# Moving the attention output bias bo from a PE product to a POOL addition on the transposed x1

## The chip, the cores and the metric

One Trainium2 chip, eight cores, the same program on each. Every core computes the first layers for all 32 batches (a batch normalisation later needs the statistics of all of them) and the later layers for its own 4 batches; the input is rolled so that these are always the first four. There is no exchange between cores. The time is device microseconds of the slowest core. Engines: PE is TensorE, DVE is VectorE, ACT is ScalarE, POOL is GpSimd, SP is SyncE, which issues the loads here.

## What is computed

Four graph layers run one after the other on x of shape 32 x 256 x 128 with one 256 x 256 adjacency matrix. The change is in the first layer, cut here to what matters:

```python
h  = relu(_layernorm((L_norm @ x) @ Wc + bc, g1, be1))
x1 = h + x
q, k, v = (x1 @ Wq), (x1 @ Wk), (x1 @ Wv)           # 4 heads of 32
attn = softmax(where(adjacency > 0, q @ k.T / sqrt(32), -1e9))
o  = (attn @ v) @ Wo + bo
x2 = _layernorm(x1 + o, g2, be2)                     # x1 + o is what wo leaves in PSUM
m  = gelu(x2 @ W1 + b1) @ W2 + b2
x  = _layernorm(x + _layernorm(x2 + m, g3, be3))     # then layers 2 to 4
```

bo is a vector of 128 values, one per feature, added to every node.

## The kernel before, in words

A setup squares a matrix fifteen times on PE to find the largest eigenvalue, and prepares weights and masks on DVE. Then the main loop takes the 32 batches through the first layer and the first products of the second. After it come the batch normalisation, the third layer and the LSTM of the fourth, for the core's own batches.

The main loop is written out by hand. Each engine has a list of steps in `ORDER_A`, each step with an offset; the loop variable i goes up by two, and step (name, off) works on batch i + off. So one pass does every step for two batches, an even and an odd one, and the batches of one pass are at different stages. Engines work through their own list in order. Between engines there are only semaphores: a step waits until its inputs are counted, and for the buffer that it writes to be free. The `LATE` table puts a few setup products into the first passes.

The steps that matter here, with the lines of the profile:

- PE: qk (L884, L885) makes q and k from x1T; S (L898) makes the scores of four heads, and waits until ACT has copied the previous batch's transposed exponentials; P0 to P3 (L907) transpose the exponentials; PV; wo; x2t (L854); w1; w2 (L966, L968).
- wo: for each half of 128 nodes it turns x1T back into node order (L937), adds bo by a bf16 product of a matrix of ones with bo16 (L938), and adds oT times Wo in fp32 (L939, two passes). All three accumulate in the bank `Ob`. bo16 holds bo split into three bf16 parts on rows 0, 32 and 64, so that the product with ones gives their sum; DVE makes it in the setup (L1156 to L1160).
- ACT: S0 to S3 are the exponentials (L638), P0 to P3 the copies to PTs (L651), x1t makes r1T by relu with scale and bias (L616), gelu has a table switch on either side, and R, v, qk, agg and l1 are copies.
- DVE: S0 to S3 add the mask and take the maximum (L1279); st2 (L1230, L1233) takes the statistics of `Ob`; n2 (L1239) normalises it after POOL's rs2.
- POOL: x1 adds r1T and the loaded xT into x1T (L512), one of four buffers; rs1 is a power (L505); rs2, rs3 and rs4 are an addition and a power (L494, L495) each; xb3 (L526) and xn (L543) prepare later tiles.

The order of POOL in one pass is: rs3, rs4, xn, rs1 (odd batch), xb3, rs4, xn, x1 (even batch b), rs1 (b+2), rs2 (b-3), rs2 (b-2), rs3, x1 (odd batch), xb3. On DVE n2 of an odd batch is followed at once by S1 and S3.

Of the kernel before, what the change touches and what calls it, by code (L numbers as in the profile page):

```python
# [16 lines left out]
P = 128  # L17
# [3 lines left out]
N = 256  # L21
J = N // P
D = 128
# [4 lines left out]
KEPT = 4  # L28
# [17 lines left out]
ALU = mybir.AluOpType  # L46
ACT = mybir.ActivationFunctionType
F32 = mybir.dt.float32
BF16 = mybir.dt.bfloat16
# [1 line left out]
AX_XY = mybir.AxisListType.XY  # L51


ROWS = ["L0_gnn_bc", "L0_gnn_bo", "L0_gnn_g3", "L0_gnn_be3", "L2_gnn_bo", "L3_gnn_bg1"]

COLS = {"L0_gnn_b1": HC, "L1_gnn_b1": HC, "L1_gnn_g1": HC, "L1_gnn_be1": HC, "L1_gnn_b2": 1, "L1_gnn_g2": 1,
        "L1_gnn_be2": 1, "L2_gnn_bq": 1, "L2_gnn_bk": 1, "L2_gnn_bv": 1, "L3_gnn_bg0": 1,
        "L3_gnn_bih": SKIP * GATES, "L3_gnn_bhh": SKIP * GATES,
        "L0_gnn_g1": 1, "L0_gnn_be1": 1, "L0_gnn_g2": 1, "L0_gnn_be2": 1, "L0_gnn_b2": 1}

SQUARES = ["L0_gnn_Wc", "L0_gnn_Wq", "L0_gnn_Wk", "L0_gnn_Wv", "L0_gnn_Wo", "L2_gnn_Wq", "L2_gnn_Wk",
           "L2_gnn_WvT", "L2_gnn_Wo", "L3_gnn_Wg0", "L3_gnn_Wg1"]
# [28 lines left out]

LATE = {
# [15 lines left out]
def wait(eng, s, v):  # L108

    if v > 0:  # L110
        eng.wait_ge(s, v)


def in_order(engine):

    order = ORDER_A[engine]
    offs = [off for _, off in order]
    lowest, highest = min(offs), max(offs)
    steps = [(name, i + off) for i in range(-highest - highest % 2, B - lowest, 2)
             for name, off in order if 0 <= i + off < B]  # L120
    for step, follower in FIRST.get(engine, []):
        if step in steps:
            steps.remove(step)
        steps.insert(steps.index(follower), step)
    return steps
# [18 lines left out]
class Chain:  # L144
# [13 lines left out]
    def link(self, ins):  # L158

        self(ins)  # L160
        self.sync()


def bodies(engine, steps, inserted=(), turn=None):

    turns = iter(range(sum(inserted.values()) if inserted else 0))
    for name, b in in_order(engine):
        for _ in range(inserted[name, b] if (name, b) in inserted else 0):
            turn(next(turns))
        steps[name](b, b % 2)  # L170


def build(nc, t, out):

    with ExitStack() as ctx:
        def sb(name, shape, dt=F32, scope=ctx):
            return scope.enter_context(nc.sbuf_tensor(name, shape, dt))

        def sem(name):
            return ctx.enter_context(nc.semaphore(name))  # L180

        def sems(prefix, names):
            return {k: sem(f"{prefix}_{k}") for k in names}
# [9 lines left out]
        ident = sb("ident", [P, P])  # L193
        ones = sb("ones", [P, P])

        rows = sb("rows", [P, len(ROWS) * D + 2])
        row = {n: rows[:, i * D:(i + 1) * D] for i, n in enumerate(ROWS)}
        scal = rows[:, len(ROWS) * D:]
        cols = sb("cols", [P, sum(COLS.values())])
        at = [sum(list(COLS.values())[:i]) for i in range(len(COLS))]  # L200
        col = {n: cols[:, a:a + k] for a, (n, k) in zip(at, COLS.items())}
# [4 lines left out]
        W2, V2 = (m.rearrange("p (c n) -> p c n", c=HC) for m in (W2, V2))  # L206
        b1g = sb("b1g", [P, HC])
        shift2 = sb("shift2", [P, 1])
        ones16 = sb("ones16", [P, P], BF16)
        bo16 = sb("bo16", [P, D], BF16)  # L210
        split = sb("split", [P, D], BF16)
        cmean = sb("cmean", [P, 2])
        cs = sb("cs", [P, 1])
        Wvo = sb("Wvo", [P, D])
# [44 lines left out]
        sa = ExitStack()  # L259
# [12 lines left out]
        def tiles(name, dt=F32):  # L272
            return sb(name, [P, J, D], dt, scope=sa)
        u1, z1, u4 = ([tiles(f"{k}_{i}") for i in range(2)] for k in ["u1", "z1", "u4"])
        sq1 = tiles("sq1")
        r1T = [sb(f"r1T{i}", [P, N], scope=sa) for i in range(2)]
        x1T = [sb(f"x1T{i}", [P, N], scope=sa) for i in range(KEPT)]
        QK = [sb(f"QK{i}", [P, 2, N], scope=sa) for i in range(2)]
        V = [tiles(f"V{i}") for i in range(2)]
        nmax = sb("nmax", [P, HEADS, J], scope=sa)  # L280
# [8 lines left out]
        n3, xb3 = tiles("n3"), tiles("xb3")  # L289
# [36 lines left out]
        s_adj, s_const, s_eye = sem("s_adj"), sem("s_const"), sem("s_eye")  # L326
# [18 lines left out]
        act_PT = [sem(f"act_PT{h}") for h in range(HEADS)]  # L345
        dve = sems("dve", ["e2", "st1", "z1", "rinv", "oT", "st2", "n2", "st3", "t4", "u4", "st4", "bnH"])
        dve_max = [sem(f"dve_max{h}") for h in range(HEADS)]
        pool = sems("pool", ["rs1", "x1", "rs2", "rs3", "xb3", "xn", "rs4", "save"])

        bnorm, MV_H, RS_H, SC_H, MV_O, RS_O, SC_O = sem("bnorm"), 1, 2, 3, 4, 5, 6  # L350
        B_ = sems("B", ["aff", "ev"])
# [11 lines left out]

        UNITS = [(p, st) for p in range(1, SKIP + 1) for st in range(p)]
        NU, NF = len(UNITS), sum(st > 0 for _, st in UNITS)

        def later_steps(u):
            return sum(st > 0 for _, st in UNITS[:u])
# [93 lines left out]
        def _(g):  # L462
# [3 lines left out]
            g.memset(nhalf[:], -0.5).then_inc(s_eye, 1)  # L466
            g.memset(eps[:], EPS).then_inc(s_eye, 1)
            g.memset(minus[:], -1.0).then_inc(s_eye, 1)
            g.memset(ones16[:], 1.0).then_inc(s_eye, 1)
            g.memset(bo16[:], 0.0).then_inc(s_eye, 1)  # L470
            g.wait_ge(s_eye, 8)
            g.affine_select(out=ident[:], in_=ident[:], compare_op=ALU.not_equal, fill=1.0, base=0,
                            pattern=[[-1, P]], channel_multiplier=1).then_inc(s_eye, 1)
            g.affine_select(out=eye2[:], in_=eye2[:], compare_op=ALU.not_equal, fill=1.0, base=0,
# [22 lines left out]
            def rstd(k, stats_done, b, done):  # L497
                g.wait_ge(stats_done, b + 1)
                root(rs[k][:], mv[k][:, :, 1], ve[k][:], J).then_inc(done, 1)
# [7 lines left out]
            def x1(b, par):  # L507
# [3 lines left out]
                wait(g, pe["wo"], b + 1 - KEPT)  # L511
                g.tensor_tensor(x1T[b % KEPT][:], r1T[par][:], Tring[:, b % (2 * RING)], ALU.add).then_inc(pool["x1"], 1)  # L512

            def rs2(b, par):
                wait(g, dve["n2"], b)
                rstd(1, dve["st2"], b, pool["rs2"])
# [19 lines left out]
            def pxn(b, par):  # L536
# [9 lines left out]
                if b < OWN:  # L546
                    g.wait_ge(pool["xn"], b + 1)
                    chain.sync()
                    g.tensor_scalar(X[:, b, :, :], Xn[par][:], 1.0, 0.0, ALU.mult, ALU.add).then_inc(pool["save"], 1)

            bodies("POOL", {"rs1": rs1, "x1": x1, "rs2": rs2, "rs3": rs3, "xb3": pxb3, "rs4": rs4, "xn": pxn},
                   LATE["POOL"],
                   lambda i: less_product(EARLY + i))

# [204 lines left out]

        @block.tensor  # L760
        def _(pt):
            pt.wait_ge(s_eye, 10)

            def turn_matrix(bk, m):
                for c in range(J):
# [53 lines left out]
            for k in range(SQUARINGS):  # L819
# [10 lines left out]
                for m in range(J):  # L830
                    bk = (Sb, Pb)[k % 2][m]
                    for c in range(J):
                        mm = pt.matmul(bk[:, 0:N], src[:, c, m * P:(m + 1) * P], src[:, c, :],
                                       start=(c == 0), stop=(c == J - 1))
# [97 lines left out]
            def wo(b, par):  # L932

                pt.wait_ge(dve["oT"], b + 1)
                for j in range(J):
                    o = Ob[:, j * P:(j + 1) * P]
                    pt.transpose(o, x1T[b % KEPT][:, j * P:(j + 1) * P], ident[:])  # L937
                    pt.matmul(o, ones16[:], bo16[:], start=False, stop=False, skip_group_check=True)  # L938
                    mm = pt.matmul(o, oT[:, j * P:(j + 1) * P], w["L0_gnn_Wo"][:], start=False, stop=True,  # L939
                                   skip_group_check=True)  # L940
                mm.then_inc(pe["wo"], 1)
# [35 lines left out]
            def l1(b, par):  # L977
                pt.wait_ge(act["agg"], b + 1)
                wait_bank(wb_before[par], WB_FREED, "l1", b)
                for c in range(HC):  # L980
                    mm = pt.matmul(Wb[par][:, c * N:(c + 1) * N], V1[:, c * P:(c + 1) * P], aggT[par][:],  # L981
                                   start=True, stop=True)
                mm.then_inc(pe["l1"], 1)

            steps = {"x1t": x1t, "qk": qk, "v": v, "S": S, "PV": PV, "wo": wo, "x2t": x2t, "w1": w1,
                     "w2": w2, "agg": agg, "l1": l1}
            for h in range(HEADS):
# [115 lines left out]
        def _(d):  # L1103
            chain = Chain(d, dchain)
            link = chain.link
# [4 lines left out]
            link(d.tensor_tensor(Sym[:], A_nat[:], A_T[:], ALU.add))  # L1110
            link(d.tensor_reduce(deg[:, 0:J], Sym[:], AX_X, ALU.add, apply_absolute_value=True))
            link(d.tensor_reduce(part[:, 0, 0:1], deg[:, 0:J], AX_X, ALU.max))
            d.wait_ge(s_eye, 10)

            d.tensor_scalar(prod[:, 0, 0:P], ident[:], part[:, 0, 0:1], None, ALU.mult).then_inc(s_part, 1)
            chain(d.tensor_scalar(Pw[1][:], eye2[:], 0.5, None, ALU.mult))
# [27 lines left out]
            def masks():  # L1144
                d.wait_ge(s_const, 16 * NLOADS)
                chain(d.tensor_scalar(BvSpread[:], ones[:], col["L2_gnn_bv"][:, 0:1], None, ALU.mult))
                chain(d.tensor_scalar(w["L0_gnn_Wq"][:], w["L0_gnn_Wq"][:], HD ** -0.5, None, ALU.mult))
                chain(d.tensor_scalar(w["L2_gnn_Wq"][:], w["L2_gnn_Wq"][:], D ** -0.5, None, ALU.mult))
                chain(d.tensor_scalar(col["L2_gnn_bq"][:], col["L2_gnn_bq"][:], D ** -0.5, None, ALU.mult))
                chain(d.tensor_tensor(bl[:], col["L3_gnn_bih"][:], col["L3_gnn_bhh"][:], ALU.add))  # L1150
                chain(d.tensor_tensor(shift2[:], col["L0_gnn_be2"][:], col["L0_gnn_b2"][:], ALU.add))

                bo = row["L0_gnn_bo"]
                for part_ in range(3):
                    line = slice(32 * part_, 32 * part_ + 1)
                    link(d.tensor_copy(bo16[line, :], bo[line, :]))  # L1156
                    for rest in range(32 * (part_ + 1), 96, 32):
                        line_ = slice(rest, rest + 1)
                        link(d.tensor_copy(split[line_, :], bo[line_, :]))
                        link(d.tensor_tensor(bo[line_, :], bo[line_, :], split[line_, :], ALU.subtract))  # L1160
                chain(d.tensor_scalar(MaskBias[:], A_nat[:], 0.0, MASKED, ALU.is_le, ALU.mult))
                link(d.tensor_scalar(ScoreBias[:], A_nat[:], 0.0, MASKED, ALU.is_equal, ALU.mult))
                link(d.scalar_tensor_tensor(ScoreBias[:], A_nat[:], scal[:, 0:1], ScoreBias[:], ALU.mult, ALU.add))
# [27 lines left out]

            degrees()
            masks()
            chain.sync()
            others = [(normalised_adjacency, refinement), (scaled_transpose,), (transposed_refinement,)]
# [317 lines left out]
```

## Time and profile before

| | us |
|---|---|
| three runs | 630.83, 671.85, 631.85 |
| median | 631.85 |
| the profiled execution, own time | 631.68 |
| its span (core 0, the slowest; the others 625.6 to 628.4) | 629.8 |

| engine | busy us of 629.8 | share | instructions |
|---|---|---|---|
| PE | 566.6 | 90% | 4438 |
| ACT | 435.4 | 69% | 1195 |
| DVE | 414.9 | 66% | 1694 |
| POOL | 230.6 | 37% | 451 |

The setup takes about the first 65 us, the main loop lasts to about 480. Busy time says how much work an engine has, not what it waits for: an engine that is busy nearly always may still be late because of another. The granted TensorE clock, on average, is 0.964 of full speed on core 0, and 1.00 in the steady part of the main loop.

### The profile page before, as it was taken

How to read it: one execution, taken by the hardware profiler on the slowest of the kernel's cores; microseconds unless marked ns; L12 is line 12 of the kernel's file. 1: busy time of each engine (PE TensorE's matmuls, PEld its weight loads, DVE VectorE, ACT ScalarE, POOL GpSimd, SP SyncE). 2: the span in 40 equal slices, each digit the busy share in tenths (PEclk: the TensorE clock that was granted, in tenths of full speed). 3: DMA queues.
4: the chain of work that ended last, by engine and by line, in shares of the span. 5: the costliest groups of instructions: out<-in, count | busy, mean ns of one | idle time of the engine just before them, and what ended most of it. 6: DMA issues, size and time to landing. Idle time of an engine off the chain costs nothing.

```text
span 629.8 us, 14023 instructions; the slowest of 8 cores (625.6 to 629.8 us)
## 1 busy us (share of the span) xinstructions
PE 566.6 (90%) x4438; PEld 450.9 (72%) x4438; DVE 414.9 (66%) x1694; ACT 435.4 (69%) x1195; POOL 230.6 (37%) x451
## 2 busy tenths in 40 slices
PE   4999799889999999999999999999864985989993
PEld 3899788767877777877878778777653433876883
DVE  5521534788889889889888888877853345743435
ACT  1443376979989889989989989989732933537552
POOL 1321433274464465355355446335442004020001
PEclk9999899999999999999999999999987896989987
DMA  8930000011011011011011011000000000000001
GB/s 252 322 101 0 2 2 2 3 35 35 2 36 35 2 35 34 3 35 36 2 35 35 2 35 36 2 2 2 2 1 1 0 1 1 1 0 1 1 2 33
DMA packets 14008, 18.28 MB, mean 29 GB/s; under 512 B 880, under 2 KB 10864, under 8 KB 13296
## 3 DMA queue, kind: packets, MB, share of 16 engines
q1 hardware_dynamic: 13936, 17.40, 9.1%
q8 instruction: 36, 0.59, 0.4%
q14 instruction: 36, 0.29, 0.2%
HBM read 16.87 MB, written 0.52 MB: 28 GB/s over the span
## 4 chain that ended last, share of the span: by engine, by line
PE 59%; DVE 8%; ACT 3%; issue 3%; POOL 2%; POOLq 0%; DVEq 0%; ACTq 0%
PE bank L907 7%; PE bank L1078 6%; PE bank L862 6%; PE bank L997 5%; PE bank L898 4%; PE bank L981 4%; PE bank L957 4%; PE bank L968 4%; PE bank L927 3%; PE bank L854 3%; PE bank L849 2%; PE bank L939 2%; PE bank L922 2%; PE bank L884 2%; PE bank L885 2%
## 5 line engine op out<-in xcount | busy, mean ns | idle before, releaser
L638 ACT ACTIVATE Ex<-bank,nmax 128x256 f32<-128x256 f32 x256 | 119.0, 478 | 43.2 <-DVE nmax L1279 43.2
L1279 DVE CUSTOM_DVE_ANT_0 bank<-bank,MaskBias 128x256 f32<-128x256 f32 x256 | 100.8, 450 | 21.2 <-PE bank L898 21.1
L494 POOL TENSOR_TENSOR ve<-mv,eps 128x2 f32<-128x2 f32 x104 | 22.6, 217 | 164.8 <-DVE mv L1233 163.6
L495 POOL TENSOR_TENSOR rs<-ve,nhalf 128x2 f32<-128x2 f32 x104 | 72.8, 700 | 8.1
L907 PE MATMUL bank<-ident,Ex 128*128 128x128 f32 x512 | 72.6, 275 | 1.6 <-ACT Ex L638 1.3
L651 ACT ACTIVATE PTs<-bank 128x512 f32<-128x512 f32 x128 | 66.6, 628 | 0.7 <-POOL Hall L482 0.7
L907 PEld LDWEIGHTS bank<-ident,Ex 128*128 128x128 f32 x512 | 58.5, 141 | 6.6 <-ACT Ex L638 5.2
L638 ACT ACTIVATION_READ_ACCUMULATOR Ex<-bank,nmax 128x1 f32 x256 | 53.6, 209 | 0.0
L1230 DVE BATCH_NORM_STATS2 bn<-bank 128x6 f32<-128x128 f32 x128 | 31.6, 288 | 18.8 <-PE bank L939 9.3
L482 POOL TENSOR_TENSOR Hall<-rows,Yt 128x512 f32<-128x512 f32 x16 | 20.8, 1302 | 58.6 <-ACT Yt L588 58.6
L862 PE MATMUL bank<-AhT,Xn 128*128 128x256 f32 x128 | 37.9, 420 | 4.2 <-POOL Xn L543 4.1
L898 PE MATMUL bank<-QK 32*128 32x256 f32 x512 | 36.7, 398 | 5.4 <-ACT PTs L651 5.1
L1078 PE MATMUL bank<-Hall,Wih 128*128 128x128 f32 (+3 forms) x144 | 38.1, 417 | 2.8 <-DVE Hall L1457 2.7
L968 PE MATMUL bank<-weights,hT 128*128 128x128 f32 x256 | 37.3, 275 | 0.0
L898 PEld LDWEIGHTS bank<-QK 32*128 32x128 f32 x512 | 24.5, 184 | 16.9 <-issue 16.7
L997 PE MATMUL bank<-Hall,weights 128*128 128x512 f32 x64 | 30.1, 635 | 7.0 <-ACT Hall L698 7.0
L1279 DVE DVE_READ_ACCUMULATOR2_ANT nmax<- 128x1 f32 x256 | 35.8, 140 | 0.0
L862 PEld LDWEIGHTS bank<-AhT,Xn 128*128 128x128 f32 x128 | 22.8, 197 | 17.7 <-issue 10.4
L1078 PEld LDWEIGHTS bank<-Hall,Wih 128*128 128x128 f32 x144 | 27.8, 202 | 10.0 <-DVE Hall L1457 4.9
L1239 DVE TENSOR_SCALAR n<-bank,mv,rs 128x128 f32<-128x128 f32 x64 | 23.2, 403 | 16.8 <-POOL rs L495 16.8
L957 PE MATMUL bank<-x2T,weights 128*128 128x256 f32 x128 | 34.1, 393 | 0.0
L981 PE MATMUL bank<-aggT,weights 128*128 128x256 f32 x128 | 33.7, 388 | 0.4 <-DVE n L1319 0.4
(239 smaller groups left out, 1395.1 us busy)
## 6 DMA issues: line engine op xcount, KB each, us to landing
Tring<-in_xT SPq DMA_DIRECT2D x16, 256.0 KB, 3.0
Xring<-in_x SPq DMA_DIRECT2D x16, 256.0 KB, 3.4
Hall<-in_xT SPq DMA_DIRECT2D x1, 2048.0 KB, 19.1
weights<-in_weights SPq DMA_DIRECT2D x1, 1152.0 KB, 10.6
Hall<-in_xT SPq DMA_DIRECT2D x1, 1024.0 KB, 12.9
Wih<-in_L_gnn_WihT SPq DMA_DIRECT2D x1, 1024.0 KB, 20.8
Whh<-in_L_gnn_WhhT SPq DMA_DIRECT2D x1, 1024.0 KB, 23.0
Hall<-in_xT SPq DMA_DIRECT2D x1, 768.0 KB, 8.2
```

Of the source, the lines that this page charges most:

```text
L495: return g.tensor_tensor(out_, tmp, nhalf[:, 0:n_], ALU.pow)
L638: e = a.activation(Ex[h][:, j, :], Hd[h][:, j * N:(j + 1) * N], ACT.Exp, scale=-1.0, bias=nmax[:, h, j:j + 1], accum_out=rsum[par][:, h, j ...
L651: a.activation(PTs[par][:, :, h, :], Hd[h][:].rearrange("p (k n) -> p k n", k=J), ACT.Copy)\
L862: mm = pt.matmul(bk[:, 0:N], lhs[:, c, :], rhs[:, c, :], start=(c == 0), stop=(c == J - 1))
L898: mm = pt.matmul(Hd[h][:, j * N:(j + 1) * N], heads[:, 0, j * P:(j + 1) * P], heads[:, 1, :], start=True, stop=True)
L907: mm = pt.transpose(Hd[h][:, k * N + j * P:k * N + (j + 1) * P], Ex[h][:, j, k * P:(k + 1) * P], ident[:])
L957: mm = pt.matmul(Wb[par][:, c * N:(c + 1) * N], W1[:, c * P:(c + 1) * P], x2T[b % (2 * KEPT)][:], start=True, stop=True)
L968: mm = pt.matmul(Wb[par][:, j * P:(j + 1) * P], hT[b % KEPT][:, c, j * P:(j + 1) * P], W2[:, c, :], start=False, stop=(c == HC - 1), skip_ ...
L981: mm = pt.matmul(Wb[par][:, c * N:(c + 1) * N], V1[:, c * P:(c + 1) * P], aggT[par][:], start=True, stop=True)
L997: mm = pt.matmul(bank[par][:], V2[:, k, :], H[k].rearrange("p (c n) -> p c n", c=NCH)[:, c, :], start=(k == 0), stop=(k == HC - 1))
L1078: return pt.matmul(shaped(bank[4 * s + gi], p), wt[:, p - 1, gi, :], rhs, start=start, stop=stop)
L1279: e = d.tensor_tensor_reduce(o, o, MaskBias[:, j, :], -1.0, LARGEST, ALU.add, ALU.min, nmax[:, h, j:j + 1])
```

## The change

- `L0_gnn_bo` moves from the bias rows (broadcast to all partitions) to the bias columns (one value per partition).
- The tiles ones16, bo16 and split go, with two memsets on POOL and nine small operations on DVE in the setup. Four tiles x1bT come.
- POOL gets a step x1b in its order, right behind each x1: it waits for x1's semaphore and writes x1bT = x1T + bo, with bo as a per-partition scalar.
- PE's wo waits for x1b, turns x1bT back in place of x1T, and has no bf16 product.

```diff
     "POOL": [("rs3", -7), ("rs4", -8), ("xn", -8), ("rs1", -1), ("xb3", -6), ("rs4", -7), ("xn", -7),
-        ("x1", -2), ("rs1", 0), ("rs2", -5), ("rs2", -4), ("rs3", -6), ("x1", -1), ("xb3", -5)],
+        ("x1", -2), ("x1b", -2), ("rs1", 0), ("rs2", -5), ("rs2", -4), ("rs3", -6), ("x1", -1), ("x1b", -1), ("xb3", -5)],
...
-            g.memset(ones16[:], 1.0).then_inc(s_eye, 1)
-            g.memset(bo16[:], 0.0).then_inc(s_eye, 1)
-            g.wait_ge(s_eye, 8)
+            g.wait_ge(s_eye, 6)
...
+            def x1b(b, par):
+
+                g.wait_ge(pool["x1"], b + 1)
+                g.tensor_scalar(x1bT[b % KEPT][:], x1T[b % KEPT][:], col["L0_gnn_bo"][:, 0:1], None, ALU.add)\
+                 .then_inc(pool["x1b"], 1)
...
             def wo(b, par):

                 pt.wait_ge(dve["oT"], b + 1)
+                pt.wait_ge(pool["x1b"], b + 1)
                 for j in range(J):
                     o = Ob[:, j * P:(j + 1) * P]
-                    pt.transpose(o, x1T[b % KEPT][:, j * P:(j + 1) * P], ident[:])
-                    pt.matmul(o, ones16[:], bo16[:], start=False, stop=False, skip_group_check=True)
+                    pt.transpose(o, x1bT[b % KEPT][:, j * P:(j + 1) * P], ident[:])
                     mm = pt.matmul(o, oT[:, j * P:(j + 1) * P], w["L0_gnn_Wo"][:], start=False, stop=True,
                                    skip_group_check=True)
                 mm.then_inc(pe["wo"], 1)
...
-                bo = row["L0_gnn_bo"]
-                for part_ in range(3):
-                    line = slice(32 * part_, 32 * part_ + 1)
-                    link(d.tensor_copy(bo16[line, :], bo[line, :]))
-                    for rest in range(32 * (part_ + 1), 96, 32):
-                        line_ = slice(rest, rest + 1)
-                        link(d.tensor_copy(split[line_, :], bo[line_, :]))
-                        link(d.tensor_tensor(bo[line_, :], bo[line_, :], split[line_, :], ALU.subtract))
```

## Rows read from the trace of the kernel before

**Rows 1.** Busy time by stretch: us, PE, PEld, DVE, ACT, POOL, clock, DMA.

```profile
200.00:300.00 100.00, 98.28 (x929) 77.43 (x926) 84.57 (x383) 87.58 (x263) 52.32 (x107) 1.00 0.09 28
```

**Rows 2.** Waits, 150 to 430 us: waiter, releaser, us in total, times, longest.

```profile
PE bank L898 <- ACT PTs L651: 2.9, 12, 0.2
...
ACT Ex L638 <- DVE nmax L1279: 31.5, 24, 1.7
...
DVE n L1239 <- POOL rs L495: 11.6, 12, 1.2
```

**Rows 3.** Timeline of PE, 246 to 272: start, duration, operation, idle before.

```profile
246.41 1.15 PE L898 MATMUL bank<-QK 32*128 32x256 f32 x16 [0.24 <-ACT PTs L651]
...
255.65 1.15 PE L898 MATMUL bank<-QK 32*128 32x256 f32 x16
...
269.57 1.15 PE L898 MATMUL bank<-QK 32*128 32x256 f32 x16 [0.24 <-ACT PTs L651]
```

**Rows 4.** Timeline of ACT, the same stretch.

```profile
248.52 0.47 ACT L638 ACTIVATE Ex<-bank,nmax 128x256 f32<-128x256 f32 x1 [1.23 <-DVE nmax L1279]
...
257.84 0.47 ACT L638 ACTIVATE Ex<-bank,nmax 128x256 f32<-128x256 f32 x1 [1.36 <-DVE nmax L1279]
```

**Rows 5.** Timeline of POOL, the same stretch: x1, rs1, rs2.

```profile
253.64 0.81 POOL L512 TENSOR_TENSOR x1T<-r1T,Tring 128x256 f32<-128x256 f32 x1 [0.38 <-ACT r1T L616]
254.41 0.70 POOL L505 TENSOR_TENSOR rs<-ve,nhalf 128x2 f32<-128x2 f32 x1
255.13 0.28 POOL L494 TENSOR_TENSOR ve<-mv,eps 128x2 f32<-128x2 f32 x1
255.49 0.70 POOL L495 TENSOR_TENSOR rs<-ve,nhalf 128x2 f32<-128x2 f32 x1
```

**Rows 6.** Timeline of DVE, the same stretch: S1, n2, S1.

```profile
247.61 0.43 DVE L1279 CUSTOM_DVE_ANT_0 bank<-bank,MaskBias 128x256 f32<-128x256 f32 x1 [0.39 <-PE bank L898]
...
256.30 0.73 DVE L1239 TENSOR_SCALAR n<-bank,mv,rs 128x128 f32<-128x128 f32 x2 [0.94 <-POOL rs L495]
256.94 0.42 DVE L1279 CUSTOM_DVE_ANT_0 bank<-bank,MaskBias 128x256 f32<-128x256 f32 x1
```

**Rows 7.** Chain that ended last, same stretch: one half of wo, four passes of w2.

```profile
253.29 0.11 PE bank L937
253.40 0.06 PE bank L938
253.46 0.28 PE bank L939 x2
...
264.06 0.45 PE bank L968 x4
```

**Rows 8.** The same chain at the end of the loop: the last wo.

```profile
458.03 0.06 PE bank L938
```

**Rows 9.** Timeline of DVE in the setup: bo's first and last step, the next wait.

```profile
17.05 0.21 DVE L1156 CAST bo<-rows 1x128 bf16<-1x128 f32 x1
...
20.31 0.22 DVE L1156 CAST bo<-rows 1x128 bf16<-1x128 f32 x1
...
26.11 0.69 DVE L1133 CUSTOM_DVE_ANT_0 prod<-Pw,eye 128x512 f32<-128x512 f32 x1 [4.00 <-ACT Pw L602]
```

**Rows 10.** POOL's operations by line and shape: busy us, mean ns, idle before.

```profile
L543 POOL TENSOR_SCALAR Xn<-u,nmu,rs 128x128 f32<-128x128 f32 x64 | 28.5, 455 | 3.3
...
L549 POOL TENSOR_SCALAR X<-Xn 128x256 f32<-128x256 f32 x4 | 1.6, 408 | 0.4
```

**Rows 11.** Timeline of POOL: xb3 behind the odd batch's x1.

```profile
267.97 0.73 POOL L526 TENSOR_TENSOR xb<-Xring,rows 128x256 f32<-128x256 f32 x1 [0.55 <-DVE u L1330]
```

**Rows 12.** Timeline of POOL: an even batch's x1, early and last, and rs2.

```profile
114.56 0.81 POOL L512 TENSOR_TENSOR x1T<-r1T,Tring 128x256 f32<-128x256 f32 x1 [7.30 <-ACT r1T L616]
...
415.87 0.80 POOL L512 TENSOR_TENSOR x1T<-r1T,Tring 128x256 f32<-128x256 f32 x1 [0.40 <-ACT r1T L616]
417.37 0.20 POOL L494 TENSOR_TENSOR ve<-mv,eps 128x2 f32<-128x2 f32 x1 [0.69 <-DVE mv L1233]
```

More of the change, by code:

```diff
@@ L51 @@
 AX_XY = mybir.AxisListType.XY
-ROWS = ["L0_gnn_bc", "L0_gnn_bo", "L0_gnn_g3", "L0_gnn_be3", "L2_gnn_bo", "L3_gnn_bg1"]
+ROWS = ["L0_gnn_bc", "L0_gnn_g3", "L0_gnn_be3", "L2_gnn_bo", "L3_gnn_bg1"]
 COLS = {"L0_gnn_b1": HC, "L1_gnn_b1": HC, "L1_gnn_g1": HC, "L1_gnn_be1": HC, "L1_gnn_b2": 1, "L1_gnn_g2": 1,
@@ L58 @@
         "L3_gnn_bih": SKIP * GATES, "L3_gnn_bhh": SKIP * GATES,
-        "L0_gnn_g1": 1, "L0_gnn_be1": 1, "L0_gnn_g2": 1, "L0_gnn_be2": 1, "L0_gnn_b2": 1}
+        "L0_gnn_g1": 1, "L0_gnn_be1": 1, "L0_gnn_g2": 1, "L0_gnn_be2": 1, "L0_gnn_b2": 1, "L0_gnn_bo": 1}
 SQUARES = ["L0_gnn_Wc", "L0_gnn_Wq", "L0_gnn_Wk", "L0_gnn_Wv", "L0_gnn_Wo", "L2_gnn_Wq", "L2_gnn_Wk",
@@ L208, in build @@
         shift2 = sb("shift2", [P, 1])
-        ones16 = sb("ones16", [P, P], BF16)
-        bo16 = sb("bo16", [P, D], BF16)
-        split = sb("split", [P, D], BF16)
         cmean = sb("cmean", [P, 2])
@@ L276, in build @@
         r1T = [sb(f"r1T{i}", [P, N], scope=sa) for i in range(2)]
-        x1T = [sb(f"x1T{i}", [P, N], scope=sa) for i in range(KEPT)]
+        x1T, x1bT = ([sb(f"{k}{i}", [P, N], scope=sa) for i in range(KEPT)] for k in ("x1T", "x1bT"))
         QK = [sb(f"QK{i}", [P, 2, N], scope=sa) for i in range(2)]
@@ L347, in build @@
         dve_max = [sem(f"dve_max{h}") for h in range(HEADS)]
-        pool = sems("pool", ["rs1", "x1", "rs2", "rs3", "xb3", "xn", "rs4", "save"])
+        pool = sems("pool", ["rs1", "x1", "x1b", "rs2", "rs3", "xb3", "xn", "rs4", "save"])
         bnorm, MV_H, RS_H, SC_H, MV_O, RS_O, SC_O = sem("bnorm"), 1, 2, 3, 4, 5, 6
@@ L549, in pxn @@
                     g.tensor_scalar(X[:, b, :, :], Xn[par][:], 1.0, 0.0, ALU.mult, ALU.add).then_inc(pool["save"], 1)
-            bodies("POOL", {"rs1": rs1, "x1": x1, "rs2": rs2, "rs3": rs3, "xb3": pxb3, "rs4": rs4, "xn": pxn},
+            bodies("POOL", {"rs1": rs1, "x1": x1, "x1b": x1b, "rs2": rs2, "rs3": rs3, "xb3": pxb3, "rs4": rs4, "xn": pxn},
                    LATE["POOL"],
@@ L761, in _ @@
         def _(pt):
-            pt.wait_ge(s_eye, 10)
+            pt.wait_ge(s_eye, 8)
             def turn_matrix(bk, m):
@@ L1112, in _ @@
             link(d.tensor_reduce(part[:, 0, 0:1], deg[:, 0:J], AX_X, ALU.max))
-            d.wait_ge(s_eye, 10)
+            d.wait_ge(s_eye, 8)
             d.tensor_scalar(prod[:, 0, 0:P], ident[:], part[:, 0, 0:1], None, ALU.mult).then_inc(s_part, 1)
```

## The prediction

> **What bounds the kernel now.** I went from the share of busy time to the waits, and from there to the order of time in one pair of batches. The windows view [rows 1] gives PE 98.28 us of work in 100 us of the steady stretch, ACT 87.58, DVE 84.57, POOL 52.32. By that PE looks like the bound, and the change takes work from PE. The waits [rows 2] speak against reading it so: in 280 us (12 pairs of batches) PE stands 12 times, once a pair, before S (L898) for ACT's last copy PTs (L651); ACT stands 24 times, twice a pair, for DVE's maximum (L1279), and for nothing else; DVE stands 12 times for POOL's rs (L495) ahead of n2. Small waits that come back once in every pair are the marks of a ring, and a ring sets the period however busy PE is.
>
> The timeline of one pair closes it. An even batch's S starts at 246.41 on PE and the next even batch's at 269.57 [rows 3]: the period is 23.16 us. In between:
> - ACT waits 1.23 us for the maximum, starts its exponentials at 248.52, and runs on without a further wait into r1T [rows 2, 4].
> - POOL waits 0.38 for r1T, does x1 of an even batch b at 253.64, rs1(b+2) at 254.41, the two steps of rs2(b-3) at 255.13 and 255.49 [rows 5].
> - DVE, after 0.94 us of waiting for rs2, does n2(b-3) at 256.30; next in its written order is S1(b-1), at 256.94 [rows 6].
> - ACT, after 1.36 us of waiting, starts that batch's exponentials at 257.84 [rows 4] and, by the waits [rows 2], doesn't wait again before the next pair: its own queue (exponentials, two table switches, gelu, copies) is the length of this half.
> - PE's S at 269.57 has waited 0.24 for the copy that ends that queue [rows 3].
>
> So POOL's short row of x1, rs1, rs2 stands in the ring, between two stretches of ACT. PE's other limit on DVE's S1 is close but not last: in the even half DVE starts S1 at 247.61, 1.20 us after PE's S began, and waited for it [rows 3, 6]; 1.20 after the odd batch's S at 255.65 is 256.85, 0.09 before n2 lets S1 go.
>
> **What is removed.** wo loses 64 bf16 products (two a batch, L938). On the chain of one wo half the transpose takes 0.11, the bf16 product 0.06 and the two passes of the fp32 product 0.28 [rows 7], 0.45 together. Four fp32 passes of the same width in w2 take 0.45 [rows 7], 0.11 each, so without the bf16 product the half should be 3 x 0.11 = 0.33. The gain is 0.11 a half, 0.22 a batch, 7.0 us over 32 batches if every one of them were on the path. The TensorE page of the Trainium skill (TensorE: Matmul & The Clock Gate, section "Wait — 56ns, not 53.3ns?") gives 55.6 ns from start to start for a bf16 product of this width at full clock; by it the 64 products would be 3.6 us instead. The row is dearer, as the fp32 passes behind the product are spread as well, so I keep 0.11.
>
> Where does it go? In the half with ACT's long queue, wo shortens PE's way to an S that waits 0.24 for ACT already: the wait becomes 0.46. In the other half wo(b-3) lies ahead of qk(b), which needs x1(b), done at 253.64 + 0.81 = 254.45 [rows 5]; PE would reach it sooner and wait. DVE gets st2's input 0.22 sooner, but POOL isn't free for rs2 before 255.11 (rs1's 254.41 + 0.70). So I count nothing in the steady pairs. At the drain the last batch's wo is on the chain itself [rows 8], which is worth 0.2 us; of the ramp I claim nothing.
>
> In the setup DVE loses nine small operations on one row each, done by 20.5; afterwards it sits 4.00 us idle ahead of 26.11 for ACT's squaring [rows 9]. That wait covers them: nothing. Were it gone, they would be worth the 3.5 us between 17.0 and 20.5. POOL's two memsets and the moved bias row (one row less broadcast, one column more) come before the same wait: nothing.
>
> **What is added.** x1b on POOL, 32 times, 128x256 fp32 plus a per-partition bias, right behind x1 and ahead of rs1 and rs2. No such instruction is in the trace. Nearest below is L549, the same size and form with constants: 408 ns. Nearest above is L543, 128x128 with two per-partition operands: 455 ns [rows 10]; were all of that per element, 256 elements would take 0.91. A 128-element L549 lies between 204 and 408, so two such operands cost 0.05 to 0.25 and one costs 0.02 to 0.13. That gives 0.43 to 0.53; I take 0.48, nearer to L549 as size and operation count are its own, with 0.41 and 0.90 as ends. A gain is excluded: an instruction more in an in-order queue frees nothing.
>
> x1b also waits for x1's own semaphore. Between rs2's two steps such a wait on the engine's own result leaves 0.08 us (255.13 + 0.28 = 255.41, to 255.49), while rs1 now follows x1 with no gap [rows 5]. So with d for x1b's own duration the row shifts by d + 0.08 = 0.56 us (ends 0.49 and 0.98). Queued behind it on POOL are rs1(b+2), whose user z1 stands behind n2 and S1 in DVE's order, and rs2(b-3), whose user n2 waits already. n2 holds back S1(b-1) on DVE, S1 holds ACT, ACT's full queue holds the next S. I find no slack: POOL is free for rs2 at 255.11 and starts it at 255.13.
>
> For an odd batch, x1b comes ahead of xb3, which begins at 267.97 after 0.55 us of idleness [rows 11]. 0.08 + 0.48 = 0.56 fits, give or take 0.01; at 0.90 it would run 0.4 over, against the 0.39 that DVE waits for PE ahead of the even S1 [rows 6]. Were that idle time gone, each would cost its 0.56 like the others, 16 x 0.56 = 9 us more at most.
>
> How often? x1 of an even batch comes at 114.56 in the first pair in this order and at 415.87 in the last [rows 12]; at 23.16 us each that is 14. In the last there is no rs1 behind it, and rs2's first step waits 0.69 us for DVE until 417.37 [rows 12]: 416.67 + 0.56 = 417.23, so x1b is hidden there. 13 remain. PE's new wait for x1b ahead of wo costs nothing: by the written orders wo(b) comes three batches behind x1(b), so the wait is met long before PE reaches it and holds nothing queued behind it.
>
> **The sum.** 13 x 0.56 = 7.3, less 0.2 at the drain: +7.1 us. The profiled execution took 631.68 us (span 629.8 and 1.9 around it), against a median of 631.85, so I leave the difference of 0.2 out: 631.7 + 7.1 = 638.8. With x1b at 0.41: 13 x 0.49 - 0.2 = 6.2, 637.9. At 0.90: 13 x 0.98 - 0.2 = 12.5, 644.2.
>
> **Rivals.**
> - PE is the bound, and its saving counts: 631.7 - 7.0 = 624.7, x1b hidden in POOL's idle half. For it: PE's 98% [rows 1], and the mere 0.24 us a pair that PE waits. It decides if ACT's queue can contract, that is if its entries are late because of PE. Against: ACT has no wait for PE in 12 pairs [rows 2]. Faster, but not by 2%. Chance 0.1. By the 55.6 ns of the Trainium skill's TensorE page it would be 628.1.
> - Nothing moves: x1b is hidden because rs2 has to wait for DVE's st2 anyhow, as it does at 417.37. For it: rs2 starts 1.50 us after x1 there and 1.49 us after it in the regular pair, so DVE and POOL are ready together. Against: a tie has no room for another 0.56, and wo's cut brings st2 0.22 forward, which leaves more of it bare. It would need DVE's S1 to have other cover. 631.5, from 630.5 to 632.5. Chance 0.15.
> - x1b is dearer than any row: POOL works through a per-partition operand at more than L543's rate, or is held by DVE's traffic, so that a pair grows by over 1.0 us; from there the kernel is slower by more than 2%: 13 x 1.0 - 0.2 = 12.8, 644.5 and up. Against: the largest of POOL's operations on this size, with two streams to read, is x1's own 0.81 [rows 5]. Chance 0.08.
>
> **How the numbers follow.** The forecast has 0.67 and its own range is 637.9 to 644.2. 2% (12.6 us) is about what a measurement of this kernel can tell from no change, so the forecast counts as within 2%, though with a sign. The range runs from 630.5, to take in the case that nothing moves, to 644.2, the dear end of x1b; the faster case and the dearest are left out, 0.18. Within 2%: 0.67 + 0.15 + 0.1 less a little at each end, 0.90; slower 0.08; faster 0.02.
>
> **What would show it.** In the changed kernel the period from even S to even S should be 23.7 us, not 23.16; PE's wait before the even S should grow to about 0.5, and a wait for x1T should appear or grow at qk; DVE's wait ahead of n2 should grow from 0.94 to about 1.5, S1(b-1) following at once; x1b should take 0.48 and the next rs1 start 0.56 later behind x1. A period of 22.7 would show PE the bound; an ACT with new gaps inside its queue would show that I drew the ring wrongly. The prediction falls most easily on x1b's duration, and on DVE finding S1 ready ahead of n2 in a way that I don't see, since its order is fixed.

## The result, and the profile after

The changed kernel takes 642.18 us (641.95 to 642.6) against 631.5, a ratio of 1.0173 with a 95% interval of 1.0153 to 1.0193: slower by 10.7 us, 10.9 by the ratio, and so by less than 2%. Forecast were 638.8, with 630.5 to 644.2 as the range. The ratios, here and below, leave out executions in a second, slower state, such as the one of 671.85 us among the four of the kernel before.

The added time lies in the loop. On core 0 the first S starts at 79.36 before and at 79.57 after; the last at 440.52 and 452.99. The loop between them grew from 361.16 to 373.42 us, by 12.3; on the other cores it grew by 11.4 to 12.3. What follows the loop was 2.0 us shorter on core 0 and 1.0 to 1.9 shorter on five others, but 1.0 and 3.8 longer on cores 6 and 5. That stretch varies by such amounts from execution to execution, along with the granted clock (0.95 to 0.97 among the runs below), so I compare kernels by the length of the loop first and by the ratio second.

The windows view of the changed kernel over 100 us, with the columns of [rows 1]; this and the rows down to the experiments are of core 6, its slowest:

```profile
200.00:300.00 100.00, 93.93 (x862) 73.19 (x860) 82.57 (x368) 85.08 (x248) 58.02 (x111) 1.00 0.09 25
```

PE, ACT and DVE all do less in the same time, POOL alone does more: 58.02 us against 52.32. The waits of the changed kernel between 150 and 430 us:

```profile
PE bank L855 <- ACT aggT L679: 6.6, 11, 0.6
PE bank L899 <- ACT PTs L652: 2.9, 12, 0.2
...
ACT Ex L639 <- DVE nmax L1272: 40.1, 23, 2.7
...
DVE n L1232 <- POOL rs L490: 23.3, 12, 2.5
```

Against [rows 2], DVE's wait for POOL's rs has doubled, from 11.6 to 23.3 us in 12 pairs, and ACT's wait for DVE has grown from 31.5 to 40.1. The added time passes from POOL over DVE to ACT. PE's wait ahead of S has stayed at 0.24 a time; PE now loses 0.6 a pair to ACT elsewhere.

One pair in the order of time. PE, the S of an even batch, an odd one and the next even one, with qk and the step behind P3 in between:

```profile
250.52 1.15 PE L899 MATMUL bank<-QK 32*128 32x256 f32 x16 [0.24 <-ACT PTs L652]
...
257.91 0.60 PE L908 MATMUL bank<-ident,Ex 128*128 128x128 f32 x4
258.61 0.70 PE L885 MATMUL bank<-x1T,weights 128*128 128x256 f32 x2
...
259.76 1.15 PE L899 MATMUL bank<-QK 32*128 32x256 f32 x16
...
274.59 1.15 PE L899 MATMUL bank<-QK 32*128 32x256 f32 x16 [0.24 <-ACT PTs L652]
```

The period is 24.07 us where [rows 3] give 23.16. From the even S to the odd one it is 9.24 in both kernels; the 0.91 lies between the odd S and the next even one, 14.83 against 13.92. POOL in that pair, at the even batch's x1 and behind the odd batch's:

```profile
248.18 1.03 POOL L512 TENSOR_SCALAR x1bT<-x1T,cols 128x256 f32<-128x256 f32 x1
249.18 0.73 POOL L527 TENSOR_TENSOR xb<-Xring,rows 128x256 f32<-128x256 f32 x1
...
257.75 0.80 POOL L507 TENSOR_TENSOR x1T<-r1T,Tring 128x256 f32<-128x256 f32 x1 [0.39 <-ACT r1T L617]
258.66 0.93 POOL L512 TENSOR_SCALAR x1bT<-x1T,cols 128x256 f32<-128x256 f32 x1
259.55 0.72 POOL L500 TENSOR_TENSOR rs<-ve,nhalf 128x2 f32<-128x2 f32 x1
260.24 0.20 POOL L489 TENSOR_TENSOR ve<-mv,eps 128x2 f32<-128x2 f32 x1
260.52 0.69 POOL L490 TENSOR_TENSOR rs<-ve,nhalf 128x2 f32<-128x2 f32 x1
```

x1b takes 0.93 us for an even batch and 1.03 for an odd one. rs1 starts 1.80 us after x1, against 0.77 in [rows 5]. rs2's first step takes 0.20 with 0.28 to the next, where before it took 0.28 with 0.36, so 0.91 us of the shift is left at n2. DVE and ACT behind it:

```profile
261.32 0.73 DVE L1232 TENSOR_SCALAR n<-bank,mv,rs 128x128 f32<-128x128 f32 x2 [1.92 <-POOL rs L490]
261.97 0.42 DVE L1272 CUSTOM_DVE_ANT_0 bank<-bank,MaskBias 128x256 f32<-128x256 f32 x1
```

```profile
262.86 0.47 ACT L639 ACTIVATE Ex<-bank,nmax 128x256 f32<-128x256 f32 x1 [2.27 <-DVE nmax L1272]
```

0.94 became 1.92 at n2 [rows 6], 1.36 became 2.27 at ACT [rows 4]. 13 pairs at 0.91 are 11.8 of the loop's 12.3 us; the rest is mainly in two early pairs, which grew by 1.3 each.

### The profile page after: what moved, and what is told of

Same layout as the page of the kernel before. It is cut to its first block, busy times and chain, and to the rows that moved or that the text cites. A ratio compares the mean times of both kernels' runs of the same rounds, so it can differ in the third digit from the quotient of the medians.

```text
span 640.4 us, 13948 instructions; the slowest of 8 cores (637.3 to 640.4 us)
## 1 busy us (share of the span) xinstructions
PE 561.4 (88%) x4374; PEld 444.5 (69%) x4374; DVE 415.1 (65%) x1685; ACT 435.4 (68%) x1195; POOL 260.3 (41%) x481
## 4 chain that ended last, share of the span: by engine, by line
PE 32%; ACT 16%; issue 11%; DVE 9%; POOL 7%; POOLq 0%; DVEq 0%; ACTq 0%
ACT Ex L639 9%; PE bank L1079 6%; PE bank L998 5%; PE bank L908 4%; PE bank L969 3%; PE bank L899 2%; PE bank L982 2%; PE bank L863 2%; POOL rs L490 2%; POOL x1T L507 2%; ACT hT L670 1%; POOL rs L500 1%; DVE bank L1272 1%; DVE bn L1223 1%; PE bank L855 1%
## 5 line engine op out<-in xcount | busy, mean ns | idle before, releaser
L639 ACT ACTIVATE Ex<-bank,nmax 128x256 f32<-128x256 f32 x256 | 119.0, 477 | 55.6 <-DVE nmax L1272 55.6
## 6 DMA issues: line engine op xcount, KB each, us to landing
weights<-in_weights SPq DMA_DIRECT2D x1, 1152.0 KB, 12.3
```

Of the source, the lines that this page charges most:

```text
L639: e = a.activation(Ex[h][:, j, :], Hd[h][:, j * N:(j + 1) * N], ACT.Exp, scale=-1.0, bias=nmax[:, h, j:j + 1], accum_out=rsum[par][:, h, j ...
```

## Experiments

Eight kernels, in two groups. Loop is the time from the first S to the last on core 0; period is the median time from even S to even S there; the ratio is to the kernel before, run on the same chip, and a dash stands where none was taken. Over the cores the loop of one kernel differs by up to 1.2 us, so smaller differences between kernels are read on the same core only.

| kernel | loop us | period us | ratio (95%) |
|---|---|---|---|
| before | 361.16 | 23.17 | 1 |
| changed | 373.42 | 24.07 | 1.0173 (1.0153 to 1.0193) |
| even x1b behind rs2 | 360.0 | 23.09 | 0.9990 (0.9973 to 1.0007) |
| x1b alone, PE as before | 373.5 | 24.11 | 1.0209 (1.0177 to 1.0242) |
| cut on PE alone | 359.9 | 23.09 | 0.9990 (0.9952 to 1.0027) |
| x1b with a constant | 367.3 | 23.68 | 1.0096 (1.0074 to 1.0118) |
| prices in POOL's idle time | 360.1 | 23.10 | – |
| x1b as a broadcast sum | 370.4 | 23.90 | 1.0125 (1.0110 to 1.0141) |
| broadcast sum, even one behind rs2 | 359.6 | 23.06 | 0.9984 (0.9966 to 1.0003) |
| even behind rs2, odd x1b twice | 370.7 | 23.86 | – |

**Even x1b behind rs2.**

```diff
-        ("x1", -2), ("x1b", -2), ("rs1", 0), ("rs2", -5), ("rs2", -4), ...
+        ("x1", -2), ("rs1", 0), ("rs2", -5), ("x1b", -2), ("rs2", -4), ...
```

> The changed kernel with one step moved: in POOL's order the x1b of an even batch stands behind rs2(b-3) in place of ahead of rs1(b+2), where POOL has some 8 us of idle time; the x1b of an odd batch stays where it is. Theory (x1b costs only as it stands ahead of rs1 and rs2 in a ring of POOL, DVE and ACT; the cut on PE is worth nothing): the period from even S to even S goes back from 24.07 to 23.16 us or a little under, time 630.5 to 632, the kernel before to within 0.2%. Rival A (x1b costs by POOL's total work or by what it takes from DVE, wherever it stands): 640 to 642. Rival B (PE's cut is worth its 7 us once x1b is out of the way): 624 to 626.

Not a single operation is taken away, and the loop is back at 360.0 us. POOL does the same x1b, now ahead of 7 us of idleness (core 0):

```profile
253.00 0.69 POOL L490 TENSOR_TENSOR rs<-ve,nhalf 128x2 f32<-128x2 f32 x1
253.68 0.92 POOL L512 TENSOR_SCALAR x1bT<-x1T,cols 128x256 f32<-128x256 f32 x1
261.73 0.27 POOL L489 TENSOR_TENSOR ve<-mv,eps 128x2 f32<-128x2 f32 x1 [7.13 <-DVE mv L1226]
```

So x1b costs by its place. Both rivals fall: POOL's work costs nothing there, and PE's cut doesn't bring 7 us once x1b is out of the way. The odd x1b stayed ahead of xb3, and the loop is within 0.1 us of the one without any x1b: it is covered.

**x1b alone.** The kernel before, with this and the step in POOL's order; nobody reads x1bT:

```diff
+            def x1b(b, par):
+                g.wait_ge(pool["x1"], b + 1)
+                g.tensor_scalar(x1bT[b % KEPT][:], x1T[b % KEPT][:], col["L0_gnn_be2"][:, 0:1], None, ALU.add)\
+                 .then_inc(pool["x1b"], 1)
```

> The kernel before plus only the added half: POOL does an x1b behind each x1 at the places of the changed kernel, with another per-partition column as its operand, and nobody reads its result; PE keeps the bf16 product. Theory: the whole loss is POOL's, so 642 to 643, the same as the changed kernel. Rival (the changed kernel is the sum of a larger loss and a gain of 7 us on PE): 648 to 650.

The loop is 373.5 us, the changed kernel's 373.4: with x1b in the ring PE's cut is worth 0.1 us in all. The ratio came out 2 us higher than expected. It can't come from the loop; behind it, core 2 of the profiled execution took 192 us at a clock of 0.948 and core 0 took 186 at 0.970, so a difference of this size can arise there.

**The cut alone.** The changed kernel, without x1b in POOL's order and with:

```diff
-                pt.wait_ge(pool["x1b"], b + 1)
...
-                    pt.transpose(o, x1bT[b % KEPT][:, j * P:(j + 1) * P], ident[:])
+                    pt.transpose(o, x1T[b % KEPT][:, j * P:(j + 1) * P], ident[:])
```

> Only the removed half: no bf16 product, no bias tiles, no x1b; wo turns x1T itself, so bo is left out of the computation. Theory: the saving lies beside ACT's queue and POOL's row, so 630.5 to 631.5, some 0.2 us of it at the drain. Rival (PE bounds the loop): 624 to 626.

The loop is 1.25 us shorter than before, 0.08 in a pair, where 64 halves of wo at 0.11 each make 7 us less work for PE. Where the rest goes shows on PE and POOL (core 0):

```profile
251.56 0.27 PE L938 MATMUL bank<-ident,x1T 128*128 128x128 f32 x1
...
251.89 0.27 PE L938 MATMUL bank<-ident,x1T 128*128 128x128 f32 x1
...
252.22 0.60 PE L908 MATMUL bank<-ident,Ex 128*128 128x128 f32 x4
252.93 0.70 PE L885 MATMUL bank<-x1T,weights 128*128 128x256 f32 x2
```

```profile
252.06 0.81 POOL L507 TENSOR_TENSOR x1T<-r1T,Tring 128x256 f32<-128x256 f32 x1 [0.39 <-ACT r1T L617]
```

A half of wo is now 0.33 us (251.56, 251.89, 252.22). P3's four passes take 0.44 to 252.66; qk starts at 252.93, since x1 ends at 252.87. PE is 0.27 early and waits. In the kernel before, P3 began at 254.01 and qk at 254.50, the same with 0.05 of a gap. The cut became a wait for x1T.

**x1b with a constant.**

```diff
-                g.tensor_scalar(x1bT[b % KEPT][:], x1T[b % KEPT][:], col["L0_gnn_bo"][:, 0:1], None, ALU.add)\
+                g.tensor_scalar(x1bT[b % KEPT][:], x1T[b % KEPT][:], 1.0, 0.0, ALU.mult, ALU.add)\
```

> The changed kernel with the operand of x1b made a constant (times 1, plus 0), at the same places, so bo is left out of the computation. x1b should take 0.41 us in place of 0.93 to 1.03, as the copy of the same form in the kernel before does. Theory (the loss is x1b's duration in the ring, once in each of 13 pairs): the period goes from 24.07 to about 23.55, time 636 to 638. Rival (the loss is the place and the extra wait, not the duration): 641 to 643.

Half the time of x1b takes away half the loss: 1.0096, which is 637.6 on the 631.5 of before, and a period of 23.68, a little over the 23.55 expected. The rival (the place and the wait alone) falls. The excess is in rs1 behind x1b (core 0):

```profile
255.84 0.40 POOL L512 TENSOR_SCALAR x1bT<-x1T 128x256 f32<-128x256 f32 x1
256.21 0.87 POOL L500 TENSOR_TENSOR rs<-ve,nhalf 128x2 f32<-128x2 f32 x1
```

It takes 0.87 us in place of 0.72; the broadcast sum below shows beside what.

**Prices in POOL's idle time.**

```diff
+                    chain.link(g.tensor_scalar(price[:, 0:64], x[:, 0:64], bo[:, 0:1], None, ALU.add))
+                    chain.link(g.tensor_scalar(price[:, 0:128], x[:, 0:128], bo[:, 0:1], None, ALU.add))
+                    chain.link(g.tensor_scalar(price[:], x[:], 1.0, 0.0, ALU.mult, ALU.add))
+                    chain.link(g.tensor_scalar(price[:], x[:], bo[:, 0:1], bo[:, 0:1], ALU.add, ALU.mult))
+                    chain.link(g.tensor_tensor(price[:], x[:], bo[:, 0:1].broadcast_to([P, N]), ALU.add))
```

> The kernel with the even x1b behind rs2, plus five POOL operations behind that x1b in 8 of the passes, in POOL's idle time, into a tile that nobody reads: the addition of a per-partition column on 64 and on 128 columns; the copy with two constants on 256; the column twice (add, multiply) on 256; and the addition on 256 written as a sum of two tensors with the column broadcast. If the per-partition operand costs per element: about 0.25, 0.47, 0.41, 0.93 and 0.73 us. If it costs a fixed amount for each instruction: 0.75, 0.81, 0.41, over 1.2 and 0.73. The time of the kernel is not at issue.

POOL's operations by line and shape, in the columns of [rows 10]; the operations in the order of the diff are L518 to L522:

```profile
L521 POOL TENSOR_SCALAR price<-x1T,cols 128x256 f32<-128x256 f32 x8 | 7.5, 936 | 0.8
L522 POOL TENSOR_TENSOR price<-x1T,cols 128x256 f32<-128x256 f32 x8 | 4.9, 612 | 0.7
L519 POOL TENSOR_SCALAR price<-x1T,cols 128x128 f32<-128x128 f32 x8 | 4.8, 602 | 0.7
L518 POOL TENSOR_SCALAR price<-x1T,cols 128x64 f32<-128x64 f32 x8 | 3.5, 438 | 0.0
L520 POOL TENSOR_SCALAR price<-x1T 128x256 f32<-128x256 f32 x8 | 3.2, 405 | 0.7
```

With a per-partition column as operand, 64 elements more cost 164 ns (438 to 602) and 128 more cost 0.33 us (602 to x1b's 0.93): 2.6 ns an element on top of 0.27. Neither guess hits. The cost is mostly per element, but its fixed part is larger than the per-element guess had it: 128 columns took 0.60 us, not 0.47. A second column costs nothing (936). The same sum written as two tensors, one of them the column broadcast, takes 612 ns, two thirds, and less than the 0.73 expected from two full streams. One thing stays open: two columns on 128 elements took 455 ns in xn [rows 10], less than one column here; no run tells why.

**x1b as a broadcast sum.**

```diff
-                g.tensor_scalar(x1bT[b % KEPT][:], x1T[b % KEPT][:], col["L0_gnn_bo"][:, 0:1], None, ALU.add)\
+                g.tensor_tensor(x1bT[b % KEPT][:], x1T[b % KEPT][:], col["L0_gnn_bo"][:, 0:1].broadcast_to([P, N]), ALU.add)\
```

> The changed kernel at its own places, x1b written as a sum of two tensors with bo broadcast along the row; the result is the reference's. x1b should take 0.73 to 0.81 us in place of 0.93. Theory (the loop grows by x1b's duration in 13 pairs): between the constant's loop (367.3 us from first to last S) and the changed kernel's (373.4): 370.5 to 371.5, 1.3 to 1.4% over the kernel before. Rival (the loss comes in steps, or by the place): the same as the changed kernel, 1.7%.

The loop is 370.4 us, 0.1 under the expected range; but x1b was cheaper than expected, 0.61 us for 0.73 to 0.81, and the pair grew by 0.73, more than x1b's own time. Again rs1 is longer (core 0, POOL and then DVE):

```profile
258.64 0.61 POOL L512 TENSOR_TENSOR x1bT<-x1T,cols 128x256 f32<-128x256 f32 x1
259.21 0.89 POOL L500 TENSOR_TENSOR rs<-ve,nhalf 128x2 f32<-128x2 f32 x1
```

```profile
258.81 0.73 DVE L1241 SCALAR_TENSOR_TENSOR u<-Hall,cs 128x256 f32<-128x256 f32 x1
```

rs1 starts in the middle of DVE's u1, which reads two tensors from SBUF. In the changed kernel u1 begins at 258.81 as well and takes 0.60, and rs1 comes at 259.55, behind it, with 0.72 us (core 6). The Trainium skill's page SBUF — State Buffer, section "Who interferes with whom", states that a VectorE instruction with two SBUF inputs contends with a GpSimd instruction that reads SBUF, and that the order of issue decides which of them waits. The traces agree for u1 and a step of POOL that begins within it. Over all ten kernels and all cores, a power that began with 0.2 us or more of u1 still to run took 0.86 to 0.95 us, in each of 211 cases. In the kernel before it is rs2's first step that begins within u1, and takes 0.28 [rows 5] in place of 0.20 (DVE, core 0):

```profile
254.91 0.45 DVE L1248 SCALAR_TENSOR_TENSOR u<-Hall,cs 128x256 f32<-128x256 f32 x1
```

u1 itself takes 0.45 there, and 0.51 to 0.73 where it begins 0.1 to 0.2 us behind an x1b. It does not wait for x1b's end: in the changed kernel it is over at 259.41, x1b at 259.59. Within u4, which reads two tensors from SBUF as well but only 128 elements of each, a power kept its 0.69 to 0.73 us. No run moves u1 by itself, so the contention is read from which steps overlap.

**Broadcast sum, even one behind rs2.** The order of the first experiment with this form.

> The broadcast form of x1b, the even one behind rs2(b-3): the cheapest correct version that the runs so far point to. Theory: x1b is hidden at either price, so the loop is the one of the cut alone, 359.5 to 360, 1.2 to 1.7 us under the kernel before, ratio 0.997 to 0.999. Rival: POOL's work still costs, ratio 1.000 or more.

Loop 359.6 us, ratio 0.9984 with 0.9966 to 1.0003. The loop is 1.6 us under the kernel before, level with the other two in which no x1b stands ahead of rs1 (360.0 and 359.9); by the ratio it can't be told from the kernel before, and a ratio of 1.000, the rival's lower end, isn't excluded.

**Even behind rs2, odd x1b twice.**

```diff
+                if par:
+                    chain.link(g.tensor_scalar(x1bT[b % KEPT][:], x1T[b % KEPT][:], col["L0_gnn_bo"][:, 0:1], None, ALU.add))
```

> The kernel with the even x1b behind rs2, the odd x1b, which stands ahead of xb3, done twice. Theory: the one odd x1b of 1.03 us is hidden by 0.55 us of POOL idle ahead of xb3, 0.2 ahead of rs3 and 0.39 of DVE ahead of the even S1, and uses that up but for 0.0 to 0.1; the second one of 1.0 + 0.1 us is bare in some 15 pairs, so the loop from first to last S grows from 360.0 to 374 to 377 us. Rival (POOL has slack there): 360 to 363.

The loop grows by 10.7 us, less than the 14 to 17 expected and far more than the rival's 0 to 3. A second x1b of 0.92 + 0.09 us costs 0.77 a pair (23.86 against 23.09), so 0.24 of it was still covered: one odd x1b had left that much of the cover, where I had reckoned with 0.0 to 0.1. DVE shows where the rest is bare (core 3), at u4 ahead of the even S1:

```profile
276.71 0.65 DVE L1326 SCALAR_TENSOR_TENSOR u<-n,rs,xb 128x128 f32<-128x128 f32 x2 [1.16 <-POOL rs L490]
277.27 0.42 DVE L1275 CUSTOM_DVE_ANT_0 bank<-bank,MaskBias 128x256 f32<-128x256 f32 x1
```

In the kernel before, S1 of the even batch waits for PE's S there [rows 6]; now it waits for POOL's xb3 and rs3 through u4, and the 0.79 lies between the even S and the odd one (10.03 against 9.24).

## The prediction against the runs

- *PE isn't the bound, though it is busy for 98%.* Held. The cut took 7 us of work from PE and 1.25 us from the loop; with x1b in the ring, nothing.
- *The price of a bf16 product, 0.11 a half.* Held: 0.44 became 0.33. The 55.6 ns of the Trainium skill's page TensorE: Matmul & The Clock Gate (section "Wait — 56ns, not 53.3ns?") would have been half of that, so here the row decides; the fp32 passes behind the product had been spread by it, 0.14 each [rows 7] in place of 0.11.
- *The ring x1, rs1, rs2, n2, S1, ACT.* Held. Taken off that row, the same x1b costs nothing (0.9990); added alone, it costs all of it.
- *The duration of x1b, 0.48 us.* This is the term that was mis-sized. It is 0.93, above my upper end of 0.90 and above x1's 0.81, which I had held against a dearer x1b. So the row shifted by 1.03 in place of 0.56, DVE's wait ahead of n2 became 1.92 in place of 1.5, and the period 24.07 in place of 23.7. I had taken the constant form as the nearest row, for its equal size, and a column as a small fixed addition; the column form runs at 2.6 ns an element, where the constant form does 256 in 0.41. L543 doubled, my end, was nearest to it, but partly by luck: at its own 128 elements L543 takes 0.455 and one column took 0.602. With 0.93, my own rule d + 0.08 gives 1.01 a pair and 13.1 - 0.2 = 12.9 us for 13 pairs; the trace has 0.91, mainly because rs2's first step, which began within DVE's u1 before, now comes behind it and is 0.08 shorter. I had not seen that. A release from DVE alone does not make that step longer: it took 0.20 right behind one at 417.37 [rows 12], with no u1 beside it.
- *13 pairs.* Held: 13 x 0.91 = 11.8 of 12.3 us.
- *Nothing in the setup.* Not contradicted: the first S is at 79.36 and 79.57 on core 0. On the other cores it moved by up to 2 us, earlier on two and later on five, so a saving below that can't be seen.
- *The odd x1b is covered.* Held, but with more cover than I had counted. At 1.03 us xb3 starts 1.11 behind x1's end; less POOL's 0.55 of idleness and DVE's 0.39 ahead of the even S1, that would leave 0.17 bare. The runs covered it and 0.24 more. Some of the difference is POOL's wait for DVE ahead of rs3, 0.18 in the kernel before; the rest is not shown.
- *PE's wait ahead of S grows to 0.5.* Fell. It stayed at 0.2 to 0.3 on average in every kernel; PE's lost time in the changed kernel shows ahead of x2t (0.6 behind ACT's aggT, 0.26 behind its V) and in smaller waits. So PE is held back earlier in that half by ACT's other copies, and no slack is left to grow ahead of S. The wait for x1T at qk came as forecast (0.26 us between P3's end at 258.35 and 258.61), though the waits view hardly counts it.
- *0.2 us at the drain.* Open: behind the loop the executions differ by more than that.

The time came out 3.4 us over the forecast. The loop accounts for it and more: 13 x (0.91 - 0.56) = 4.6 us, with the shorter stretch behind the loop on core 0 against it. The place and the path were right and the price of x1b was not; that the time still fell inside the range was partly luck. With x1b's real price my own sum gives 631.7 + 12.9 = 644.6, above its end of 644.2; the shorter step of rs2 took off 13 x 0.10 = 1.3 us, and the stretch behind the loop up to 2.

## What to carry to other kernels

Moving work from the busiest engine to an idle one pays only if neither end of the move lies in a ring of small waits; look for waits that return once in every pass, and follow them in a circle, before counting busy shares. An idle engine has cheap places and dear ones: the same operation cost 12 us ahead of a step that others wait for, and nothing three operations later in the same queue. If the price of a new instruction isn't in the trace, don't weigh the nearest row of the same size above the nearest with the same kinds of operands: here the size alone missed by half, and the row with columns as operands came near, though not for a reason that the runs show.

## Not expected of the hardware

- On POOL an addition of a per-partition column to 128x256 fp32 mostly took 0.92 to 1.03 us; with constants 0.41; written as a sum of two tensors with the column broadcast 0.61.
- A power on two elements of each partition took 0.69 to 0.73 us, and 0.86 to 0.95 when it began 0.2 us or more before the end of DVE's u1, which reads two tensors from SBUF.
